# Key product and row sum of a delta-rule scan as one instruction per state row

### What is the reference?

```python
# x: (8, 512, 128); y = x + layernorm(scan(layernorm(x))); out = y + layernorm(ffn(layernorm(y)))
# scan, for each of 512 steps, 8 sequences and 4 blocks; the state S is 32 x 32:
kn = k_t / (norm(k_t) + 1e-06)
retrieved = einsum('bnij,bnj->bni', S, kn)
delta = v_t - retrieved
outer = delta[..., :, None] * kn[..., None, :]
S_upd = tanh(beta_t[..., None] * S + outer)
S_new = (1.0 - w) * S + w * S_upd          # w: routing weight of the block, 0 outside the top 2
Sq = einsum('bnij,bj->bni', S_new, q_t)
block_out = Sq * (Sq * sigmoid(Sq))
out_t = einsum('bn,bnd->bd', softmax(logits), block_out)
```

### What was edited?

Product and row sum of a half (two instructions of 128 and 132 elements) become four `tensor_tensor_reduce` instructions, one for each state row of 33 elements: 32 state columns times the key, and the value, which now stands in a 33rd column of the state, times a one that stands in a 33rd column of the key bank. The scale is -1. The state gets a ring of 32 slots instead of 4; the key banks hold 15 steps instead of 16; the key ring holds two chunks instead of one, with its own loads. The order on VectorE within a step changes, see the end of the diff.

```diff
@@ buffers
-        kn_ring = carve(CH, N)
+        kn_ring = carve(2 * CH, N)
...
-        S = carve(SR, NI, N)
-        Pk = carve(CH, NI, N + 1)
+        S = carve(CH, NI, N + 1)
+        Pk = carve(NI, N + 1)
...
-        kn_bank = [PS[:, K0 + half, :].rearrange("p (t j) -> p t j", j=N) for half in range(2)]
+        kn_bank = [PS[:, K0 + b, 0:KG * (N + 1)].rearrange("p (t j) -> p t j", j=N + 1) for b in range(2)]
@@ GpSimd
-                    nc.gpsimd.tensor_copy(Pk[:, sl, :, N].rearrange("p t i -> p i t"), v_all[:, :, bass.ds(t0, GR)])
+                    nc.gpsimd.tensor_copy(S[:, sl, :, N].rearrange("p t i -> p i t"), v_all[:, :, bass.ds(t0, GR)])
...
-                    Pq[slot // GR][:, :, slot % GR, :].rearrange("p j i -> p i j"), S[:, slot % SR],
+                    Pq[slot // GR][:, :, slot % GR, :].rearrange("p j i -> p i j"), S[:, (slot + 1) % CH, :, 0:N],
...
-                nc.gpsimd.tensor_tensor(bS[:, HALF[h]], S[:, (s - 1) % SR, HALF[h]],
+                nc.gpsimd.tensor_tensor(bS[:, HALF[h]], S[:, s, HALF[h], 0:N],
@@ ScalarE
-                nc.scalar.activation(G[:, HALF[h]], S[:, (s - 1) % SR, HALF[h]], ACT.Copy,
+                nc.scalar.activation(G[:, HALF[h]], S[:, s, HALF[h], 0:N], ACT.Copy,
...
-            def bank_kn(half, c):
-
-                act.wait_ge(ring_in[half], (c + 1) * RING_LOADS)
-                if some(c):
-                    act.wait_ge(outer_ready[1], (c - 1) * CH + (half + 1) * GR)
-                nc.scalar.activation(kn_bank[half], kn_ring[:, half * GR:(half + 1) * GR], ACT.Copy
-                                     ).then_inc(kn_banked[half], 1)
+            def bank_kn(group):
+
+                first, end = group * KG, min((group + 1) * KG, T)
+                for half in range(first // GR, (end - 1) // GR + 1):
+                    act.wait_ge(kn_in[half % 4], (half // 4 + 1) * 16)
+                if group >= 2:
+                    act.wait_ge(outer_ready[1], (group - 1) * KG)
+                while first < end:
+                    upto = min(end, (first // (2 * CH) + 1) * 2 * CH)
+                    at = first % KG
+                    ins = nc.scalar.activation(kn_bank[group % 2][:, at:at + upto - first, 0:N],
+                                               kn_ring[:, first % (2 * CH):first % (2 * CH) + upto - first], ACT.Copy)
+                    first = upto
+                ins.then_inc(kn_banked[group % 2], 1)
@@ VectorE
-            def product(h, s, v):
-
-                dve.wait_ge(blended[h], v)
-                nc.vector.tensor_tensor(Pk[:, s, HALF[h], 0:N], S[:, (s - 1) % SR, HALF[h]],
-                                        kn_bank[s // GR][:, s % GR].unsqueeze(1).to_broadcast([P, HI, N]), ALU.mult
-                                        ).then_inc(Pk_ready[h], 1)
-
-            def retrieve(h, s, v):
-
-                dve.wait_ge(Pk_ready[h], v)
-                nc.vector.tensor_reduce(delta[:, HALF[h]], Pk[:, s, HALF[h]], AX.X, ALU.add, negate=True
-                                        ).then_inc(delta_ready[h], 1)
+            def keys(g):
+                return kn_bank[g // KG % 2][:, g % KG]
+
+            def retrieve(h, row, s, v):
+
+                if row == 0:
+                    dve.wait_ge(blended[h], v)
+                i = h * HI + row
+                ins = nc.vector.tensor_tensor_reduce(out=Pk[:, i], in0=S[:, s, i], in1=keys(v - 1), scale=-1.0,
+                                                     scalar=0.0, op0=ALU.mult, op1=ALU.add,
+                                                     accum_out=delta[:, i:i + 1])
+                if row == HI - 1:
+                    ins.then_inc(delta_ready[h], 1)
...
-                    product(0, s, v)
-                    if not first:
-                        outer_product(1, before, v - 1)
-                    retrieve(0, s, v)
+                    retrieve(0, 0, s, v)
+                    retrieve(0, 1, s, v)
                     if not first:
                         add_decayed(1, v - 1)
+                    retrieve(0, 2, s, v)
+                    retrieve(0, 3, s, v)
+                    dve_between(s, 0, k, c1, c2)
                     outer_product(0, s, v)
-                    dve_between(s, 0, k, c1, c2)
-                    add_decayed(0, v)
                     if not first:
                         blend(1, before, v - 1)
+                    add_decayed(0, v)
+                    for row in range(HI):
+                        retrieve(1, row, s, v)
                     dve_between(s, 1, k, c1, c2)
-                    product(1, s, v)
                     blend(0, s, v)
-                    retrieve(1, s, v)
+                    outer_product(1, s, v)
```

More of the change, by code:

```diff
@@ L47, in sandwich @@
     SR = 4
+    KG = 15
+    KGS = (T + KG - 1) // KG
     HID = w1T.shape[1]
@@ L153, in sandwich @@
         sm_ring = carve(CH)
-        S = carve(SR, NI, N)
-        Pk = carve(CH, NI, N + 1)
+        S = carve(CH, NI, N + 1)
+        Pk = carve(NI, N + 1)
         delta = carve(NI)
+        started = carve(1)
         bS = carve(NI, N)
@@ L237, in sandwich @@
         padded = sem("padded")
-        ring_in = [sem(f"ring_in{h}") for h in range(2)]
+        kn_in = [sem(f"kn_in{h}") for h in range(4)]
+        q_in = [sem(f"q_in{h}") for h in range(2)]
+        ones_set = sem("ones_set")
         filled = [sem(f"filled{h}") for h in range(2)]
@@ L244, in sandwich @@
         blended = [sem(f"blended{h}") for h in range(2)]
-        Pk_ready = [sem(f"Pk_ready{h}") for h in range(2)]
         delta_ready = [sem(f"delta_ready{h}") for h in range(2)]
@@ L341, in store_kq, with load_kn, load_q @@
                                kq_st[:, tiles, NB * N:NB * N + N]).then_inc(kq_stored, 16)
[L343 to L350, removed]
+            def load_kn(c, half):
+                first = (c % 2) * CH + half * GR
+                sync.dma_start(kn_ring[:, first:first + GR].rearrange("p t j -> p (t j)"),
+                               kn_d[:, :, bass.ds(c * CH + half * GR, GR), :].rearrange("b n t j -> (b n) (t j)")
+                               .unsqueeze(1).to_broadcast([B * NB, IG, GR * N])).then_inc(kn_in[2 * (c % 2) + half], 16)
+            def load_q(c, half):
+                sync.dma_start(q_ring[:, half * GR:(half + 1) * GR].rearrange("p t j -> p (t j)"),
+                               q_d[:, bass.ds(c * CH + half * GR, GR), :].rearrange("b t j -> b (t j)")
+                               .unsqueeze(1).to_broadcast([B, NB * IG, GR * N])).then_inc(q_in[half], 16)
             def load_xt(c):
@@ L365, in load_next @@
                 sync.wait_ge(q_used, k * CH + (half + 1) * GR + SR)
-                load_ring((k + 1) * CH + half * GR, half)
+                load_q(k + 1, half)
+                if k + 2 < NC:
+                    load_kn(k + 2, half)
             store_kq(0)
@@ L370, in _ @@
             for half in range(2):
-                load_ring(half * GR, half)
+                load_kn(0, half)
+                load_q(0, half)
+            for half in range(2):
+                load_kn(1, half)
             for q in range(1, TQ):
@@ L394, in _ @@
             sync.wait_ge(out_stored, CHUNK_DMAS * NC)
-        RING_LOADS = 16 * 2
         GATE_STEPS = (1, 2, 7, 8)
@@ L506, in pool_steps @@
                             pool.wait_ge(sq_psum[s // GR], k)
-                        pool.wait_ge(ring_in[s // GR], (k + 1) * RING_LOADS)
+                        pool.wait_ge(q_in[s // GR], (k + 1) * 16)
                     if s or some(k):
@@ L714, in act_between @@
                         copy_x1nT(c1)
[L715 to L718, removed]
+                group, after = divmod(k * CH + s, KG)
+                if after == 5 and 1 <= group < KGS - 1:
+                    bank_kn(group + 1)
             def act_steps(k, c1, c2):
@@ L734, in _ @@
             nc.scalar.activation(warm[:, :], s1[:, 0:1], ACT.Gelu)
-            for half in range(2):
-                bank_kn(half, 0)
+            act.wait_ge(ones_set, 1)
+            for group in range(2):
+                bank_kn(group)
             act_steps(0, 0, 0)
@@ L882, in _ @@
             for h in range(2):
-                nc.vector.memset(S[:, :, HALF[h]], 0.0).then_inc(blended[h], 1)
-            nc.vector.memset(delta, 0.0).then_inc(q_used, SR)
-            def product(h, s, v):
-                dve.wait_ge(blended[h], v)
-                nc.vector.tensor_tensor(Pk[:, s, HALF[h], 0:N], S[:, (s - 1) % SR, HALF[h]],
-                                        kn_bank[s // GR][:, s % GR].unsqueeze(1).to_broadcast([P, HI, N]), ALU.mult
-                                        ).then_inc(Pk_ready[h], 1)
-            def retrieve(h, s, v):
-                dve.wait_ge(Pk_ready[h], v)
-                nc.vector.tensor_reduce(delta[:, HALF[h]], Pk[:, s, HALF[h]], AX.X, ALU.add, negate=True
-                                        ).then_inc(delta_ready[h], 1)
```

(32 more changed lines are left out.)

### What did one profiled run look like?

One profiled execution on the slowest core, in us unless ns is written; L12 is line 12 of the kernel. 1 busy time (PEld: TensorE's weight loads), 2 busy tenths in 40 slices (PEclk: granted clock), 3 DMA queues, 4 the chain that ended last, 5 costly groups with the idle time before them and its releaser, 6 DMA issues.

```text
span 1418.7 us, 21800 instructions
## 1 busy us (share of the span) xinstructions
PE 818.4 (58%) x4296; PEld 712.3 (50%) x4296; DVE 1269.4 (89%) x5751; ACT 880.4 (62%) x2714; POOL 901.5 (64%) x1875
## 2 busy tenths in 40 slices
PE   6511223665676746575656757465756567564696
PEld 3211223554565636465555646364645556463685
DVE  6379999999999999999999999999999999999911
ACT  4335565666666666766666666666666666666632
POOL 3216666667676767677676767676776767676711
PEclk9755556787877878787878778788878888787898
DMA  5950000000000000000000000000000000000000
GB/s 105 174 107 19 14 6 16 20 15 23 16 23 16 23 16 8 16 16 23 16 23 16 24 15 24 12 8 20 16 23 16 23 15 24 16 22 2 1 8 7
DMA packets 48421, 35.08 MB, mean 25 GB/s; under 512 B 23072, under 2 KB 36640, under 8 KB 48288
## 3 DMA queue, kind: packets, MB, share of 16 engines
q1 hardware_dynamic: 48288, 33.72, 9.8%
HBM read 24.80 MB, written 4.72 MB: 21 GB/s over the span
## 4 chain that ended last, share of the span: by engine, by line
DVE 63%; PE 15%; issue 13%; ACT 3%; POOL 3%; DMA 2%; SPq 1%; POOLq 0%; DVEq 0%; ACTq 0%
DVE region L917 19%; DVE region L896 14%; DVE region L889 10%; DVE PS L908 9%; DVE PS L901 7%; PE PS L1131 7%; PE PS L1162 6%; DMA v_all<-region 1%; POOL region L534 1%; ACT region L662 1%; POOL region L468 1%; ACT region L626 1%; DVE region L940 1%; SPq L331 1%; PE PS L1119 1%
## 5 line engine op out<-in xcount | busy, mean ns | idle before, releaser
L468 POOL TENSOR_TENSOR region<-region 128x128 f32<-128x128 f32 x1024 | 416.0, 406 | 389.6 <-DVE region L917 389.3
L631 ACT ACTIVATE PS<-PS 128x128 f32<-128x128 f32 x1024 | 266.9, 262 | 377.1 <-DVE PS L908 371.7
L626 ACT ACTIVATE region<-region 128x128 f32<-128x128 f32 x1024 | 407.9, 398 | 39.5 <-DVE region L917 38.8
L461 POOL TENSOR_TENSOR region<-region 128x256 f32<-128x256 f32 x512 | 376.1, 734 | 1.0 <-DVE region L917 1.0
L1162 PE MATMUL PS<-region,h 128*128 128x256 f32 x1024 | 263.5, 416 | 169.9 <-POOL region L534 155.9
L917 DVE SCALAR_TENSOR_TENSOR region<-PS,region 128x128 f32<-128x128 f32 x1024 | 350.4, 342 | 7.7 <-ACT PS L631 7.1
L1162 PEld LDWEIGHTS PS<-region,h 128*128 128x128 f32 x1024 | 207.0, 209 | 222.3 <-POOL region L534 168.0
L1119 PE MATMUL PS<-region,ident 128*128 128x128 f32 x2048 | 267.1, 298 | 79.4 <-POOL region L461 79.4
L908 DVE TENSOR_TENSOR PS<-PS,region 128x128 f32<-128x128 f32 x1024 | 298.3, 291 | 14.3 <-DVE PS L901 0.2
L1119 PEld LDWEIGHTS PS<-region,ident 128*128 128x128 f32 x2048 | 268.3, 216 | 82.0 <-issue 51.8
L889 DVE TENSOR_TENSOR region<-region,PS 128x128 f32<-128x128 f32 x1024 | 286.5, 280 | 17.3 <-issue 5.9
(11 more groups left out here) (100 smaller groups left out, 656.4 us busy)
## 6 DMA issues: line engine op xcount, KB each, us to landing
region<-kn_scratch SPq DMA_DIRECT2D x32, 256.0 KB
region<-q_scratch SPq DMA_DIRECT2D x32, 256.0 KB
region<-x_dram SPq DMA_DIRECT2D x8, 256.0 KB, 3.4
v_all<-region SPq DMA_DIRECT2D x8, 256.0 KB, 7.4
beta_all<-region SPq DMA_DIRECT2D x8, 256.0 KB, 5.4
kn_scratch<-region SPq DMA_DIRECT2D x4, 512.0 KB, 5.7
region<-x_dram SPq DMA_DIRECT2D x32, 64.0 KB
out_dram<-region SPq DMA_DIRECT2D x32, 64.0 KB
```

Source lines behind the costliest of these rows:

```text
L461: nc.gpsimd.tensor_tensor(Pq[slot // GR][:, :, slot % GR, :].rearrange("p j i -> p i j"), S[:, slot % SR], q_ring[:, slot].unsqueeze(1).to ...
L468: nc.gpsimd.tensor_tensor(bS[:, HALF[h]], S[:, (s - 1) % SR, HALF[h]], beta_ring[:, HALF[h], s].unsqueeze(2).to_broadcast([P, HI, N]), ALU ...
L626: nc.scalar.activation(G[:, HALF[h]], S[:, (s - 1) % SR, HALF[h]], ACT.Copy, scale=w_ring[:, 1, s:s + 1]).then_inc(G_ready[h], 1)
L631: nc.scalar.activation(U[h], pre[h], ACT.Tanh).then_inc(U_ready[h], 1)
```

### How long did it take before?

| | us |
|---|---|
| time, median of 3 runs | 1419.2 (1418.05 to 1419.37) |
| profiled execution, its own time | 1420.66 |
| profiled execution, span | 1418.7 |
| VectorE (DVE) busy | 1269.4 (89%) |
| GpSimd (POOL) busy | 901.5 (64%) |
| ScalarE (ACT) busy | 880.4 (62%) |
| TensorE (PE) busy | 818.4 (58%) |
| chain that ended last | DVE 63%, PE 15%, issue 13% |

### What did the forecast say?

VectorE's issue time per step was taken to bound the 512 scan steps: 8 x 0.13 + 0.10 - 0.80 - 0.23 = +0.11 us a step, +56 us, plus 15 us for filled gaps and ScalarE, gives 1490 us, range 1365 to 1640.

### Faster or slower?

The kernel now needs 3.3% more time.

| | before | after |
|---|---|---|
| time, median | 1419.05 us | 1466.26 us (1464.22 to 1466.51, 4 runs) |
| ratio | | 1.0331, 95% interval 1.0313 to 1.0349 |
| profiled execution, span | 1418.7 us | 1464.4 us |
| VectorE busy | 1269.4 us (89%) | 1314.4 us (90%) |

The account below looks back on a forecast made before the run.

Parts of the forecast that it names:

- VectorE's starts set a plain step: Scan steps: VectorE's issue time sets the end; two dependency gaps (0.12, 0.11 us) go, one of about 0.10 comes.
- The price of one row, 0.13 us: VectorE's eight row instructions a step: 33 elements cost about 0.10 us, writing the sum out extra, 0.13 each taken.
- Small work and ScalarE, 15 us: Steps where norm or gate work filled old gaps save less; half 1's earlier addition may meet busy ScalarE: 15 us more.
- The strongest way to the other side: Scan rows: sum written free, row 0.10 us, step loses 0.13 us, about 1370 us; faster by over 0.2% had 0.35.

### Why the time fell in the range though two of its terms missed

The forecast was 1490 us with a range of 1365 to 1640, slower with 0.62; 1466 us were measured. Direction and range held, but the nearness of the sum is luck: plain steps (those without small norm, gate or readout work) were put 74 us too dear, everything else 50 us too cheap, and the two errors offset each other.

- **VectorE's starts set a plain step: held.** Two dependency gaps of before (0.12 and 0.11 us) vanished and one of 0.11 us, forecast as 0.10, appeared between the fourth row and the outer product. Little is left for further gains, as the blend of half 0 now starts 0.05 us after the end of ScalarE's tanh that it needs, against 0.20 before.
- **The price of one row, 0.13 us: failed, too high.** The forecast let the written sum cost about 0.03 us on top of the elements. The accumulator's read stands in the trace as an instruction of 82 ns, but the next one starts together with it, and rows start 0.108 us apart. Eight cost 0.86 us, against 0.80 for the two products and two row sums. In place of +0.11 us a plain step lost 0.035, from 2.36 to 2.32 us: about -18 us over 512 steps where +56 was forecast.
- **Small work and ScalarE, 15 us: failed, far too low.** With -18 us from the plain pace and +47 in all, the rest costs 65 us. The two effects that the forecast named did occur. Small work no longer fills a gap: the four gate products of a chunk of 32 steps cost 0.35 us more. And VectorE's waits for ScalarE's tanh grew by 6.8 us, from 7.1 to 13.9. Two were not foreseen. VectorE's wait for TensorE's output projection grew by 7.2 us. The largest part, about half of the 65 us, is a hold by GpSimd: the readout (a product of 128 elements with two SBUF operands, every 16 steps) and a norm instruction of two elements, in two of three norms a chunk, moved behind the rows of half 1, where GpSimd's product with the query is already running. They lasted 816 ns in place of 369, and 604 in place of 157.
- **The strongest way to the other side (the sum written at no cost, a row at 0.10 us, about 1370 us): half of its condition came true, its time did not.** The sum was free, the row 0.108 us. So the step lost 0.035 us and not 0.13, and the way took the price of a row for the whole matter: what small work costs at its new place outweighs it.

The main cause has two halves, and the runs separate them. First, the row instructions save nothing: with the old order and the rows alone the kernel took 1460.4 us, 41 over before (plain steps 2.44 to 2.45 us against 2.36). Second, the new order repays this in plain steps, as it leaves one gap with rows where wide instructions keep two, but it costs where small work stands: with the old wide instructions and the new order alone the kernel took 1468.6 us, 49 over before, at plain steps of 2.35 us. Together they took 1466.3, so the two costs do not add: once the order is new, rows in place of wide instructions change the time by 2 us only. Within the changed kernel the largest single piece is the hold by GpSimd: with only the small work moved back behind the blend of half 1, the kernel took 1447.2 us, 19 of the 47 us recovered.

That the readout's hold depends on its second operand in SBUF is shown: with that input taken from PSUM, in the same place, it lasted 387 ns in place of 816. The hold was seen in one direction: where GpSimd's product had begun first (676.33 to 677.01), the readout started at 676.43 and ended at 677.24. The reverse was not seen: where the readout came first, in the kernel before, GpSimd's next product of 128 elements started 0.16 us behind it and took 409 ns on average, against 406 in all. Nor did every GpSimd instruction hold VectorE: in the kernel after, the first readout instruction, also with two SBUF inputs, stood in 13 cases beside a GpSimd copy that had begun about 0.20 us earlier and ran 0.21 us on, and took its usual 287 ns. Whether this is because a copy reads one tensor, or because most of it was over, no run separates.

For the norm instruction, with one SBUF input, only its place was tested: about 604 ns behind the rows and 162 behind the blend. One SBUF input alone is not the reason, as the row sums of the kernel before, also from SBUF to SBUF, took 279 ns where they started while GpSimd's product with the query ran (946 cases) and 281 where they did not (78). What makes the norm instruction differ is not shown.

The remaining 28 us are read from the trace and have no run of their own. With the small work moved back, a chunk still takes 80.59 us against 78.52. By steps: step 19, which waits for TensorE, +0.37; steps 12 and 13, where the blend waits for the tanh, +0.35; the four gate steps +0.43; the four steps of readout and norm +0.62; fourteen steps with other small work +0.54; seven plain ones -0.24. The waits for the tanh are 10.2 us above before, those for the projection 5.9, so 16 of the 28 us are waits for other engines; why they grew is not shown. Before, small work behind the blend filled a gap of 0.11 us that stood there anyway; now it fills none. That the 28 us belong to the order is supported by the order alone, with wide instructions and without the hold: 1457.7 us, 39 over before. How much of it is the unfilled gap, and how much the waits set off by it, was not separated.

### What carries over to other kernels?

Count what an instruction costs by the distance to the next start, as starts can overlap (the row instruction lasted 182 ns and rows started 108 apart), in a plain stretch and in the stretches with other work apart; a plain step that got faster can still belong to a kernel that got slower. Before moving small VectorE work, look at what GpSimd does at the new place: a 2-element instruction cost 0.51 us to the next start there, against about 0.07 behind the blend, so its place was worth more than its size. Small work was cheapest here where VectorE would wait anyway; an order that removes waits also removes those places (the four gate products of a chunk cost 0.35 us more without the gap).

### What did the runs show of the hardware?

- A multiply-and-add with an accumulator output is two VectorE instructions of 182 and 82 ns, but costs 107.7 ns from start to start for 33 elements and 91.1 for 17; these are averages over 91 plain steps of each kernel. From the two lengths it works out to (107.7 - 91.1) / 16 = 1.04 ns an element and 107.7 - 33 x 1.04 = 73 ns fixed for both instructions together. An outer product, which needs the sum, started 0.12 us after the start of the read (0.115 on average, 394 outer products).
- A VectorE instruction of 2 elements in SBUF took up to 0.62 us while GpSimd's product of 0.69 us ran; the accumulating rows, whose second input is in PSUM, took 184 ns where they started while that product ran (605 cases; the 21 that lay wholly inside it took 183) and 182 in all.
- Time recovered on VectorE was in part not recovered in all: cutting 0.43 us from each of two instructions a chunk brought 0.43 us a chunk and not 0.86, as later steps got longer, step 13 by 0.28 us and step 19 by 0.16.
